# A rotary embedding whose halves are swapped by DMA and joined by GpSimd, in a transformer layer on eight cores

## The chip, the cores and the metric

The kernel runs on one Trainium2 chip, the same program on all 8 cores with different inputs. A core has TensorE (PE, matrix products), VectorE (DVE), ScalarE (ACT), GpSimd (POOL) and SyncE (SP, which here issues every DMA). Each runs its own instructions in order and waits on semaphores for the others. The metric is the device time in microseconds of the slowest core.

## The reference

One decoder layer in fp32 on x of shape (4, 256, 256): local attention with rotary embedding, a cross-attention stand-in, and a mixture of 32 experts. Only the attention matters here:

```python
x = x + attn(layernorm(x))        # then x + xattn(layernorm(x)), then x + ffn(layernorm(x))
# attn: H, HK, D = 16, 4, 128; windows of W = 128 tokens
q = dot(x, q_kernel); k = dot(x, k_kernel); v = dot(x, v_kernel)
def rotate_half(x): x1, x2 = split(x, 2, axis=-1); return concatenate([-x2, x1], axis=-1)
def apply_rope(u): return u * cos + rotate_half(u) * sin
q, k = apply_rope(q), apply_rope(k)
probs = softmax(where(mask, einsum(q, window of k) * scale, -1e30))
out = dot(einsum(probs, window of v), out_kernel)
```

## The kernel before, in words

Every core does the attention of all four batches and then its own 128 rows of the rest. The attention is 16 **steps** s (4 batches times 4 key heads). A step's products are made with the head dimension on the 128 partitions: K(s) is 128x256, and the four query heads come in two units, Q(s,0) and Q(s,1), of 128x512 each. Units land in turn in the two banks of `proj_ps`, in the order of `projection_units()`; a bank is given free by the semaphore `proj_free`. Every fourth step has two units V (values) and two units X (transposes of the normalised input of the next batch).

In fp32 accuracy a product is three matmuls of rounded parts, high and low: ScalarE copies the high half (`k_hi`, `q_hi`, `pt_hi`, `o_hi`, `v_hi`), and VectorE or, for `q_lo`, GpSimd subtracts it to get the low one.

The rotation swaps the halves of the partitions. In the kernel before ScalarE copies both halves crosswise from PSUM to `swap` (L857, L858), VectorE multiplies the bank by the cosine (L1109 for K, L1112 for Q; this frees the bank), GpSimd multiplies `swap` by the signed sine (L1533, L1537), and VectorE adds (L1129), which raises `rope_done`. ScalarE then makes `k_hi` and `q_hi`, VectorE `k_lo`, GpSimd `q_lo`, and TensorE the scores (L572 and three matmuls at L495).

The rest of a step: VectorE masks the scores and takes the row maximum (`maxima`, L1146, L1148), ScalarE takes exponentials with their sums (`exps`, L898), VectorE the reciprocals of the sums once all four heads are done (`inverse_sums`, L1171), GpSimd scales the probabilities in two pieces (`normalise` 0 and 1, L1564), TensorE transposes them (three pieces, L585), ScalarE and VectorE split the transposes, TensorE multiplies by the values (`o_ps`) and, two steps later, by the output weights (`project_out`, `acc_ps`).

The order is written by hand, per engine, in **turns**. Turn t of TensorE holds the scores of step t, the transposes of step t-1, the values of t-2, the output product of t-4, and K, Q(0) and Q(1) of step t+2, with Q(1) last. The other engines have turns of their own with the same number, and nothing keeps them abreast but the semaphores. In the turns 0 to 5 GpSimd also makes the low part of one weight piece (`lower_piece`, L1524) between its two `normalise`, and ScalarE the high part (`split_piece`, L833). Turns 3, 7 and 11 hold the V units.

`bridge(n)` issues n matmuls whose result nobody uses (L664), at places where TensorE waits. SyncE issues all loads of weights and inputs in the first 27 us, two expert chunks when `ctx_rounded` is raised, three when all projections are done, and three when the attention is over.

Of the kernel before, what the change touches and what calls it, by code (L numbers as in the profile page):

```python
# [79 lines left out]
def bass_decoder_layer(  # L80
# [23 lines left out]
    act_no = {u: n for n, u in enumerate([u for u in projection_units() if u[0] != "A" and u[:2] != ("X", 0)])}  # L104
# [11 lines left out]
    with ExitStack() as top:  # L116
        def sem(name):
            return top.enter_context(nc.semaphore(name))
# [52 lines left out]
        xnt_plain = sb(ctx, "xnt_plain", [P, CC, T], F32)  # L171
        ctx.close()
# [141 lines left out]
        rope_done = sem("rope_done")  # L314
        rope_hi = sem("rope_hi")
# [121 lines left out]
        with nc.Block() as block:  # L437

            @block.sync
            def _(sp):  # L440
# [8 lines left out]

                def load_chunk(c):  # L450
                    sp.dma_start(raw_chunk(c), expert_in[:, c * CHUNK_W:(c + 1) * CHUNK_W]
                                 ).then_inc(chunk_loaded[c], 16)
# [12 lines left out]
                sp.dma_start(ctx_raw[:], ctx_in).then_inc(ctx_loaded, 16)  # L465
# [3 lines left out]
                for name in OUTS:  # L469
                    load_piece(name)  # L470
                for b in range(2, B):
                    load_x(b)

                sp.wait_ge(ctx_rounded, 1)
                for c in range(EARLY_CHUNKS):
                    load_chunk(c)

                sp.wait_ge(proj_full, len(unit_no))
                for c in range(EARLY_CHUNKS, EARLY_CHUNKS + MIDDLE_CHUNKS):
                    load_chunk(c)  # L480
# [9 lines left out]
            def _(pe):  # L490
# [197 lines left out]
                for turn in range(18):  # L688
# [35 lines left out]
                    transposes(turn - 1, 2)  # L724
                    query(turn + 2, 1)
# [102 lines left out]
            def _(act):  # L828
# [153 lines left out]
                for turn in range(18):  # L982
# [33 lines left out]
                    key(turn + 2)  # L1016
# [4 lines left out]
                    query(turn + 2, 0)  # L1021
# [60 lines left out]
            def _(dve):  # L1082
# [9 lines left out]

                def proj(unit):
                    kind, which, t = unit
                    u = unit_no[unit]
                    bank = proj_ps[:, u % 2, :]
                    dve.wait_ge(proj_act, act_no[unit] + 1)
# [5 lines left out]
                    else:  # L1103
# [4 lines left out]
                        if kind == "K":  # L1108
                            nc.vector.tensor_tensor(k_rot[:, which % 2, :], bank[:, 0:T], cos_sb[:],  # L1109
                                                    ALU.mult).then_inc(proj_free, 1)  # L1110
                        else:
                            nc.vector.tensor_tensor(  # L1112
                                q_rot[:, :, which % 2, 2 * t:2 * t + 2, :].rearrange("p b a n -> p a b n"),
                                bank.rearrange("p (a b n) -> p a b n", a=2, b=TPB),
                                cos_sb[:].rearrange("p (b n) -> p b n", b=TPB).unsqueeze(1).to_broadcast([P, 2, TPB, W]),
                                                    ALU.mult).then_inc(proj_free, 1)
# [246 lines left out]
                for turn in range(22):  # L1363
# [14 lines left out]
                    if turn >= 1:  # L1378
                        rotate_query(turn + 1, 0)
# [19 lines left out]
                    if turn >= 1:  # L1399
                        rotate_query(turn + 1, 1)  # L1400
# [3 lines left out]
                    rotate_key(turn + 2)  # L1404
# [110 lines left out]
            def _(pool):  # L1515
# [24 lines left out]
                def key_times_sin(s):  # L1540
                    if 0 <= s < STEPS:
                        times_sin(("K", s, 0))

                def query_times_sin(s, t):
                    if 0 <= s < STEPS:
                        times_sin(("Q", s, t))

# [76 lines left out]
                key_times_sin(0)  # L1624
                query_times_sin(0, 0)
                query_times_sin(0, 1)
                query_low(0, 0)
                key_times_sin(1)
                query_times_sin(1, 0)
                query_low(0, 1)  # L1630
                query_times_sin(1, 1)
# [3 lines left out]
                key_times_sin(2)  # L1635
                first_rstd(4)
                query_times_sin(2, 0)
                for turn in range(20):
# [11 lines left out]
                    if turn >= 1:  # L1650
                        query_low(turn + 1, 1)
# [9 lines left out]
                    query_low(turn + 2, 0)  # L1661
                    if turn == 6:
                        pick_own()
                    if turn >= 3:
                        first_rstd(turn + 5)
                    query_times_sin(turn + 3, 0)
                    if turn != 15:
                        second_rstd(turn - 7)
                    if turn == 14:
# [94 lines left out]
```

## Time and profile before

| what | value |
|---|---|
| median of 3 runs | 285.26 us (285.21 to 286.9) |
| the profiled execution | 286.29 us |
| its span, slowest core (core 5) | 284.4 us; cores 281.7 to 284.4 us |
| PE, DVE, ACT, POOL busy | 93%, 83%, 76%, 69% of the span |
| granted TensorE clock | 0.999 to 1.0 on all cores |
| chain that ended last | PE 69%, DVE 10%, ACT 9% |

The span runs from the first to the last instruction of the core. Busy shares are averages over all stages. Times in the rows below are microseconds from the start of the span.

### The profile page before, as it was taken

To read this page: it belongs to the slowest core of one execution; us is meant where nothing else is said; L and a number is where in the kernel's file an instruction comes from. 1 tells how busy PE (TensorE), PEld (TensorE's weight loads), DVE (VectorE), ACT (ScalarE), POOL (GpSimd) and SP (SyncE) were. 2 spreads that over 40 slices of the span, in tenths; PEclk is the share of its full clock that TensorE was granted. 3 is DMA by queue.
4 is the path that set the end of the run, shared out by engine and by line. 5 is a ranking of instruction groups with operands and counts; after the bars stand their busy time and mean duration, and the time that the engine had idled before them with its cause. 6 is when DMAs were issued, how large, how long until landed. Compare 5 with 4: busy or idle time off the path is not lost.

```text
span 284.4 us, 5714 instructions; the slowest of 8 cores (281.7 to 284.4 us)
## 1 busy us (share of the span) xinstructions
PE 265.4 (93%) x1850; PEld 239.5 (84%) x1850; DVE 236.9 (83%) x647; ACT 217.5 (76%) x559; POOL 196.3 (69%) x161
## 2 busy tenths in 40 slices
PE   8677888799999999999989999999999989999996
PEld 4356568698999899899979999999999978879995
DVE  0558978899988899899999998989898695866983
ACT  1467699999989989697869896978978879148631
POOL 0047678989699895759678664678676849509970
PEclk9999999999999999999999999999999999999999
DMA  6999500000000000000008000000058000490000
GB/s 115 263 248 307 203 3 0 2 0 3 1 3 0 0 2 1 2 1 2 0 0 298 38 3 0 2 1 2 0 170 332 1 2 0 126 363 12 1 2 18
DMA packets 4780, 17.98 MB, mean 63 GB/s; under 512 B 912, under 2 KB 1808, under 8 KB 3600
## 3 DMA queue, kind: packets, MB, share of 16 engines
q1 hardware_dynamic: 4752, 17.63, 19.6%
q8 instruction: 15, 0.25, 0.3%
q14 instruction: 13, 0.11, 0.1%
HBM read 17.50 MB, written 0.13 MB: 62 GB/s over the span
## 4 chain that ended last, share of the span: by engine, by line
PE 69%; DVE 10%; ACT 9%; issue 4%; DMA 3%; SPq 2%; POOL 2%; DVEq 0%; ACTq 0%; POOLq 0%
PE proj_ps L495 17%; PE acc_ps L495 10%; PE o_ps L495 10%; PE score_ps L495 6%; PE pt_ps L585 6%; PE score_ps L572 4%; DMA proj_raw<-wq_in 3%; PE gate_ps L495 3%; PE gate_ps L737 3%; PE up_ps L495 3%; ACT probs L898 2%; PE acc L796 2%; DVE q_rot L1129 2%; ACT swap L857 1%; DVE q_rot L1112 1%
## 5 line engine op out<-in xcount | busy, mean ns | idle before, releaser
L898 ACT ACTIVATE probs<-probs,row_max 128x128 f32<-128x128 f32 (+1 forms) x128 | 57.4, 452 | 7.7 <-DVE row_max L1148 6.9
L1564 POOL TENSOR_TENSOR probs<-probs,row_inv 128x512 f32<-128x512 f32 (+1 forms) x32 | 47.9, 1499 | 9.0 <-DVE row_inv L1171 9.0
L1537 POOL TENSOR_TENSOR swap<-swap,sin_sb 128x512 f32<-128x512 f32 x32 | 45.9, 1436 | 9.6 <-ACT swap L858 9.5
L495 PE MATMUL proj_ps<-xnt_hi,proj_hi 128*128 128x256 f32 x150 | 43.8, 292 | 4.4 <-DVE k_rot L1109 1.6
L495 PE MATMUL proj_ps<-xnt_hi,proj_lo 128*128 128x256 f32 x150 | 42.4, 283 | 0.0
L495 PE MATMUL proj_ps<-xnt_lo,proj_hi 128*128 128x256 f32 x150 | 42.3, 282 | 0.0
L1129 DVE TENSOR_TENSOR q_rot<-q_rot,swap 128x512 f32<-128x512 f32 x32 | 38.5, 1206 | 0.0
L495 PEld LDWEIGHTS proj_ps<-xnt_hi,proj_hi 128*128 128x128 f32 x150 | 28.6, 191 | 6.2 <-DVE k_rot L1109 2.2
L495 PE MATMUL acc_ps<-out_hi,o_hi 128*128 128x256 f32 x120 | 33.8, 282 | 0.0
L495 PE MATMUL acc_ps<-out_lo,o_hi 128*128 128x256 f32 x120 | 33.6, 280 | 0.0
L495 PE MATMUL acc_ps<-out_hi,o_lo 128*128 128x256 f32 x120 | 33.5, 279 | 0.0
L1085 DVE TENSOR_TENSOR pt_lo<-pt_ps,pt_hi 128x512 fp32r<-128x512 f32 x48 | 32.7, 681 | 0.0
L1554 POOL TENSOR_TENSOR q_lo<-q_rot,q_hi 128x256 fp32r<-128x256 f32 x32 | 26.2, 820 | 8.4 <-ACT q_hi L888 8.3
L1533 POOL TENSOR_TENSOR swap<-swap,sin_sb 128x256 f32<-128x256 f32 x16 | 12.6, 789 | 25.9 <-ACT swap L858 20.6
L585 PE MATMUL pt_ps<-ident,probs 128*128 128x128 f32 x192 | 28.7, 273 | 1.5 <-DVE pt_lo L1085 1.3
L857 ACT ACTIVATE swap<-proj_ps 64x512 f32<-64x512 f32 (+1 forms) x48 | 25.2, 525 | 4.5 <-PE proj_ps L495 2.4
L495 PEld LDWEIGHTS proj_ps<-xnt_lo,proj_hi 128*128 128x128 f32 x150 | 28.6, 191 | 0.0
L495 PEld LDWEIGHTS proj_ps<-xnt_hi,proj_lo 128*128 128x128 f32 x150 | 28.6, 191 | 0.0
L572 PE MATMUL score_ps<-k_rot,q_rot 128*128 128x128 f32 x128 | 25.1, 277 | 3.5 <-DVE row_max L1148 1.9
L585 PEld LDWEIGHTS pt_ps<-ident,probs 128*128 128x128 f32 x192 | 23.1, 140 | 6.1 <-issue 1.5
L910 ACT ACTIVATE pt_hi<-pt_ps 128x512 fp32r<-128x512 f32 x48 | 27.9, 587 | 0.0
L1112 DVE TENSOR_TENSOR q_rot<-proj_ps,cos_sb 128x512 f32<-128x512 f32 x32 | 21.9, 684 | 5.9 <-ACT swap L858 5.7
(259 smaller groups left out, 838.9 us busy)
## 6 DMA issues: line engine op xcount, KB each, us to landing
raw_middle<-expert_in SPq DMA_DIRECT2D x3, 1152.0 KB, 10.8
raw_end<-expert_in SPq DMA_DIRECT2D x3, 1152.0 KB, 11.8
raw_early<-expert_in SPq DMA_DIRECT2D x2, 1152.0 KB, 8.7
proj_raw<-wq_in SPq DMA_DIRECT2D x4, 512.0 KB, 12.1
out_raw<-wo_in SPq DMA_DIRECT2D x4, 512.0 KB, 12.7
x_res<-x_in SPq DMA_DIRECT2D x4, 256.0 KB, 11.3
ctx_raw<-ctx_in SPq DMA_DIRECT2D x1, 1024.0 KB, 15.1
proj_raw<-wk_in SPq DMA_DIRECT2D x1, 512.0 KB, 8.0
```

The source lines that it names most:

```text
L495: last = nc.tensor.matmul(dst, a, b_, start=start and n == 0, stop=stop and n == 2, skip_group_check=skip)
L572: nc.tensor.matmul(bank[:, 0:W], q_rot[:, 0, s % 2, h, :], k_rot[:, s % 2, 0:W], start=True, stop=True)
L585: last = nc.tensor.transpose(pt_ps[:, m % 2, h * W:(h + 1) * W], probs[:, s % 2, h, c * W:(c + 1) * W], ident[:])
L857: nc.scalar.activation(swap[0:P // 2, j, 0:n], bank[P // 2:P, 0:n], ACT.Copy)
L898: last = nc.scalar.activation(p, p, ACT.Exp, bias=row_max[:, s % 2, h, blk:blk + 1], scale=-1.0, accum_out=row_sum[:, s % 2, h, blk:blk + 1])
L910: nc.scalar.activation(pt_hi[:, c, :], pt_ps[:, m % 2, :], ACT.Copy).then_inc(pt_hi_done, 1)
L1085: return nc.vector.tensor_tensor(dst, src, hi.bitcast(F32), ALU.subtract)
L1112: nc.vector.tensor_tensor(q_rot[:, :, which % 2, 2 * t:2 * t + 2, :].rearrange("p b a n -> p a b n"), bank.rearrange("p (a b n) -> p a b n ...
L1129: nc.vector.tensor_tensor(dst, dst, add, ALU.add).then_inc(rope_done, 1)
L1537: nc.gpsimd.tensor_tensor(v, v, sin_sb[:].unsqueeze(1).to_broadcast([P, 2, T]), ALU.mult).then_inc(rope_sin, 1)
L1554: nc.gpsimd.tensor_tensor(q_lo[:, s % 2, hs, :], q_rot[:, 1, s % 2, hs, :], q_hi[:, s % 2, hs, :].bitcast(F32), ALU.subtract).then_inc(q_l ...
L1564: nc.gpsimd.tensor_tensor(p, p, inv, ALU.mult).then_inc(prob_norm, 1)
```

## The change

From step 2 on (`BY_SCALAR = 2`) ScalarE no longer touches the rotation. VectorE waits for the product itself and multiplies the bank twice, by the cosine into `k_rot` or `q_rot` and by the sine into a new tile `turned`; the second multiplication frees the bank. SyncE then issues two DMAs which carry the halves of `turned` crosswise to `swap` (64 partitions each; 64 KB each for K, 128 KB each for Q), and GpSimd subtracts `swap` and raises `rope_done`. The subtractions of K, Q(0) and Q(1) of step t+2 stand in GpSimd's turn t behind both `normalise`, and both `q_lo` behind them; `first_rstd` moves ahead of them. ScalarE makes `q_hi` of both halves of the next step one behind the other, ahead of the exponentials of heads 2 and 3.

SyncE's order changes too: `wo1`, `wo2`, `wo3`, `ctx_in` and the first two expert chunks are issued between or behind the swaps, chunks in three parts, and chunk 1 to 4 once the last rotation is done. The unused matmuls go from 20 to 14: 2, 4 and 4 at the old first three places, 2 ahead of the scores of head 2 in turn 1, 2 ahead of Q(1) in turn 1; those of turn 2 are gone.

```diff
-BRIDGE_KEY, BRIDGE_QUERY, BRIDGE_TURN, BRIDGE_PROBS, BRIDGE_ROWS, BRIDGE_SCORES = 3, 4, 4, 3, 3, 3
+BRIDGE_KEY, BRIDGE_QUERY, BRIDGE_TURN, BRIDGE_SCORES, BRIDGE_LAST = 2, 4, 4, 2, 2
+BY_SCALAR = 2
...
+                def swap_halves(unit):
+                    kind, which, t = unit
+                    j, n = (0, T) if kind == "K" else (1 + t, 2 * T)
+                    sp.wait_ge(proj_free, freed(unit_no[unit]))
+                    sp.wait_ge(rope_done, 3 * (which - 1) + j + 1)
+                    sp.dma_start(swap[0:P // 2, j, 0:n], turned[P // 2:P, j, 0:n]).then_inc(swapped[j], 16)
+                    sp.dma_start(swap[P // 2:P, j, 0:n], turned[0:P // 2, j, 0:n]).then_inc(swapped[j], 16)
...
+                for s in range(BY_SCALAR, STEPS):
+                    for part, unit in enumerate((("K", s, 0), ("Q", s, 0), ("Q", s, 1))):
+                        swap_halves(unit)
+                        if s == 12:
+                            sp.wait_ge(ctx_rounded, 1)
+                            load_part(0, part)
+                    if s < 5:
+                        load_piece(f"wo{s - 1}")
+                    if s == 5:
+                        sp.dma_start(ctx_raw[:], ctx_in).then_inc(ctx_loaded, 16)
+                sp.wait_ge(rope_done, 3 * STEPS)
+                for c in range(1, EARLY_CHUNKS + MIDDLE_CHUNKS):
                     load_chunk(c)
...
                 def proj(unit):          # VectorE
+                    if kind in "KQ" and which >= BY_SCALAR:
+                        j = 0 if kind == "K" else 1 + t
+                        dve.wait_ge(proj_full, u + 1)
+                        dve.wait_ge(score_full, 4 * (which - 1))
+                        wait(dve, swapped[j], 32 * (which - BY_SCALAR))
+                        cosine(unit)
+                        if kind == "K":
+                            last = nc.vector.tensor_tensor(turned[:, 0, 0:T], bank[:, 0:T], sin_sb[:], ALU.mult)
...
+                        last.then_inc(proj_free, 1)
+                        return
...
+                def rotate(unit):        # GpSimd
...
+                    pool.wait_ge(proj_free, freed(unit_no[unit]))
+                    pool.wait_ge(swapped[j], 32 * (which - BY_SCALAR + 1))
...
+                    nc.gpsimd.tensor_tensor(dst, dst, turn_, ALU.subtract).then_inc(rope_done, 1)
...
                     normalise(turn, 1)
-                    query_times_sin(turn + 2, 1)
-                    key_times_sin(turn + 3)
+                    if turn >= 3:
+                        first_rstd(turn + 5)
+                    key_turned(turn + 2)
+                    query_turned(turn + 2, 0)
+                    query_turned(turn + 2, 1)
```

GpSimd's turns 0 and 1, in the kernel before. `proj_lo` is the low part of a weight piece, `probs` the scaling of a step's probabilities in two pieces.

```order
L1564 TENSOR_TENSOR probs<-probs,row_inv 128x4x128 [waits recip_done]
L1524 TENSOR_TENSOR proj_lo<-proj_raw,proj_hi 128x1024 [waits piece_high5]
L1564 TENSOR_TENSOR probs<-probs,row_inv 128x4x256 [waits recip_done]
L1537 TENSOR_TENSOR swap<-swap,sin_sb 128x512 [waits proj_act]
L1533 TENSOR_TENSOR swap<-swap,sin_sb 128x256 [waits proj_act]
L1554 TENSOR_TENSOR q_lo<-q_rot,q_hi 128x256 [waits rope_hi]
L1537 TENSOR_TENSOR swap<-swap,sin_sb 128x512 [waits proj_act]
L1564 TENSOR_TENSOR probs<-probs,row_inv 128x4x128 [waits recip_done]
```

The same stretch in the changed kernel.

```order
L1618 TENSOR_TENSOR probs<-probs,row_inv 128x4x128 [waits recip_done]
L1558 TENSOR_TENSOR proj_lo<-proj_raw,proj_hi 128x1024 [waits piece_high5]
L1618 TENSOR_TENSOR probs<-probs,row_inv 128x4x256 [waits recip_done]
L1588 TENSOR_TENSOR k_rot<-k_rot,swap 128x256 [waits swapped0,proj_free,rope_done]
L1588 TENSOR_TENSOR q_rot<-q_rot,swap 128x2x2x128 [waits swapped1,proj_free]
L1588 TENSOR_TENSOR q_rot<-q_rot,swap 128x2x2x128 [waits swapped2,proj_free]
L1608 TENSOR_TENSOR q_lo<-q_rot,q_hi 128x256 [waits rope_hi] x2
L1618 TENSOR_TENSOR probs<-probs,row_inv 128x4x128 [waits recip_done]
```

What raises `rope_done` for step 2 now stands behind the scaling of step 0; before, it was VectorE's addition, and GpSimd's multiplication for K stood a turn earlier.

ScalarE in turn 1, before, from the exponentials of step 1, head 0, on; the wait of `k_hi` is the one for K of step 2.

```order
L898 ACTIVATE probs,row_sum<-probs,row_max 128x256
L879 ACTIVATE k_hi<-k_rot 128x256 [waits rope_done]
L910 ACTIVATE pt_hi<-pt_ps 128x512 [waits pt_full]
L871 ACTIVATE xn<-x_res,shift,rstd 128x256 [waits proj_full,shift_ready]
L871 ACTIVATE xn<-x_res,shift,rstd 128x256
L833 ACTIVATE proj_hi<-proj_raw 128x1024 [waits piece_loaded2]
L898 ACTIVATE probs,row_sum<-probs,row_max 128x128 [waits score_max]
L898 ACTIVATE probs,row_sum<-probs,row_max 128x256
L888 ACTIVATE q_hi<-q_rot 128x256 [waits rope_done]
L857 ACTIVATE swap<-proj_ps 64x256 [waits rope_done,proj_full]
L858 ACTIVATE swap<-proj_ps 64x256
```

The same stretch in the changed kernel.

```order
L920 ACTIVATE probs,row_sum<-probs,row_max 128x256
L901 ACTIVATE k_hi<-k_rot 128x256 [waits rope_done]
L932 ACTIVATE pt_hi<-pt_ps 128x512 [waits pt_full]
L893 ACTIVATE xn<-x_res,shift,rstd 128x256 [waits proj_full,shift_ready]
L893 ACTIVATE xn<-x_res,shift,rstd 128x256
L855 ACTIVATE proj_hi<-proj_raw 128x1024 [waits piece_loaded2]
L920 ACTIVATE probs,row_sum<-probs,row_max 128x128 [waits score_max]
L920 ACTIVATE probs,row_sum<-probs,row_max 128x256
L910 ACTIVATE q_hi<-q_rot 128x256 [waits rope_done] x2
L920 ACTIVATE probs,row_sum<-probs,row_max 128x128 [waits score_max]
```

The copies to `swap` are gone and the second `q_hi` moved up; the place of `k_hi`, ahead of everything else of the turn but the first exponentials, is the same.

## Rows read from the trace of the kernel before

**Rows 1.** Chain that ended last: start us, us; K and Q(0) in turns 3, 4, 6, 8, 9
```profile
69.16 2.16 PE proj_ps L495 x18
...
81.33 2.16 PE proj_ps L495 x18
...
107.38 2.16 PE proj_ps L495 x18
...
134.66 2.16 PE proj_ps L495 x18
...
148.69 2.16 PE proj_ps L495 x18
```

**Rows 2.** Windows, turns 0 to 3: stretch and length, busy us per engine, clock
```profile
34.15:56.70 22.55, 18.67 (x134) 16.33 (x135) 18.94 (x59) 21.19 (x57) 18.89 (x16) 1.00 0.02 6
56.70:69.16 12.46, 12.34 (x86) 11.13 (x85) 12.20 (x34) 12.13 (x33) 11.19 (x9) 1.00 0.01 2
```

**Rows 3.** Groups by line and form: busy us, mean ns
```profile
L857 ACT ACTIVATE swap<-proj_ps 64x512 f32<-64x512 f32 x32 | 19.1, 596 | 1.7 <-PE proj_ps L495 0.6
```

**Rows 4.** Source lines on VectorE, duration ns min/median/max
```profile
L1112 DVE TENSOR_TENSOR q_rot<-proj_ps,cos_sb x32: 676/683/692, 18.0 to 208.1; 128x512 f32<-128x512 f32 x32
...
L1129 DVE TENSOR_TENSOR q_rot<-q_rot,swap x32: 675/1090/2316, 22.2 to 215.4; 128x512 f32<-128x512 f32 x32
L1129 DVE TENSOR_TENSOR k_rot<-k_rot,swap x16: 409/1005/1421, 18.6 to 205.3; 128x256 f32<-128x256 f32 x16
```

**Rows 5.** VectorE's timeline: K(2) by the cosine, reciprocals of steps 1 to 3
```profile
36.92 0.42 DVE L1109 TENSOR_TENSOR k_rot<-proj_ps,cos_sb 128x256 f32<-128x256 f32 x1
...
50.90 0.19 DVE L1171 RECIPROCAL row_inv<-row_sum 128x8 f32<-128x8 f32 x1
...
62.83 0.19 DVE L1171 RECIPROCAL row_inv<-row_sum 128x8 f32<-128x8 f32 x1
...
75.87 0.19 DVE L1171 RECIPROCAL row_inv<-row_sum 128x8 f32<-128x8 f32 x1
```

**Rows 6.** GpSimd's timeline, turns 0 and 1
```profile
37.09 0.69 POOL L1572 TENSOR_TENSOR rstd<-mean_var,minus_half 128x2 f32<-128x2 f32 x1 [0.35 <-DVE mean_var L1217]
...
47.17 0.73 POOL L1533 TENSOR_TENSOR swap<-swap,sin_sb 128x256 f32<-128x256 f32 x1
...
49.41 1.28 POOL L1537 TENSOR_TENSOR swap<-swap,sin_sb 128x512 f32<-128x512 f32 x1 [0.81 <-ACT swap L858]
51.17 1.04 POOL L1564 TENSOR_TENSOR probs<-probs,row_inv 128x512 f32<-128x512 f32 x1 [0.47 <-DVE row_inv L1171]
52.17 2.38 POOL L1524 TENSOR_TENSOR proj_lo<-proj_raw,proj_hi 128x1024 fp32r<-128x1024 f32 x1
...
55.19 1.90 POOL L1564 TENSOR_TENSOR probs<-probs,row_inv 128x1024 f32<-128x1024 f32 x1
```

**Rows 7.** ScalarE's timeline, turn 1
```profile
42.30 0.40 ACT L879 ACTIVATE k_hi<-k_rot 128x256 fp32r<-128x256 f32 x1
42.60 0.57 ACT L910 ACTIVATE pt_hi<-pt_ps 128x512 fp32r<-128x512 f32 x1
43.08 1.08 ACT L871 ACTIVATE xn<-x_res,shift,rstd 128x256 f32<-128x256 f32 x2
44.07 1.05 ACT L833 ACTIVATE proj_hi<-proj_raw 128x1024 fp32r<-128x1024 f32 x1
45.02 0.39 ACT L898 ACTIVATE probs<-probs,row_max 128x128 f32<-128x128 f32 x1
...
45.90 0.40 ACT L888 ACTIVATE q_hi<-q_rot 128x256 fp32r<-128x256 f32 x1
```

**Rows 8.** ScalarE's timeline, turn 16: first part of expert chunk 1
```profile
228.56 0.85 ACT L955 ACTIVATE high_early<-raw_early 128x768 fp32r<-128x768 f32 x1
```

**Rows 9.** DMA issues: KB each, median us to landing
```profile
raw_middle<-expert_in SPq DMA_DIRECT2D x3, 1152.0 KB, 10.8
...
out<-res SPq DMA_DIRECT2D x1, 128.0 KB, 1.7
```

More of the change, by code:

```diff
@@ L314, in bass_decoder_layer @@
         rope_done = sem("rope_done")
+        swapped = [sem(f"swapped{j}") for j in range(3)]
         rope_hi = sem("rope_hi")
@@ L468, in _ @@
                     sp.dma_start(dst[:], src).then_inc(late_loaded, 16)
[L469 to L479, printed above, removed]
+                load_piece("wo0")
+                load_x(2)
+                load_x(3)
+                for s in range(BY_SCALAR, STEPS):
[10 more added lines that the diff above has]
+                for c in range(1, EARLY_CHUNKS + MIDDLE_CHUNKS):
                     load_chunk(c)
@@ L724, in _ @@
                     transposes(turn - 1, 2)
+                    if turn == 1:
+                        bridge(BRIDGE_LAST)
                     query(turn + 2, 1)
@@ L1091, in lower_piece, with cosine @@
                     lower(w_flat(name, 1), w_raw(name), w_flat(name, 0)).then_inc(piece_low[n], 1)
+                def cosine(unit):
+                    kind, which, t = unit
+                    bank = proj_ps[:, unit_no[unit] % 2, :]
+                    if kind == "K":
+                        return nc.vector.tensor_tensor(k_rot[:, which % 2, :], bank[:, 0:T], cos_sb[:], ALU.mult)
+                    return nc.vector.tensor_tensor(
+                        q_rot[:, :, which % 2, 2 * t:2 * t + 2, :].rearrange("p b a n -> p a b n"),
+                        bank.rearrange("p (a b n) -> p a b n", a=2, b=TPB),
+                        cos_sb[:].rearrange("p (b n) -> p b n", b=TPB).unsqueeze(1).to_broadcast([P, 2, TPB, W]),
+                        ALU.mult)
                 def proj(unit):
@@ L1107, in proj @@
                         wait(dve, score_full, 4 * (which - 1))
[L1108 to L1116, printed above, removed]
+                        cosine(unit).then_inc(proj_free, 1)
                 def rotate(unit):
@@ L1538, in times_sin, with key_turned, query_turned @@
                                                 ALU.mult).then_inc(rope_sin, 1)
-                def key_times_sin(s):
-                    if 0 <= s < STEPS:
+                def rotate(unit):
+                    kind, which, t = unit
+                    j = 0 if kind == "K" else 1 + t
+                    if which == BY_SCALAR and kind == "K":
+                        pool.wait_ge(rope_done, 3 * BY_SCALAR)
+                    pool.wait_ge(proj_free, freed(unit_no[unit]))
+                    pool.wait_ge(swapped[j], 32 * (which - BY_SCALAR + 1))
+                    if kind == "K":
+                        dst, turn_ = k_rot[:, which % 2, :], swap[:, 0, 0:T]
+                    else:
+                        dst = q_rot[:, :, which % 2, 2 * t:2 * t + 2, :].rearrange("p b a n -> p a b n")
+                        turn_ = swap[:, j, :].rearrange("p (a b n) -> p a b n", a=2, b=TPB)
+                    nc.gpsimd.tensor_tensor(dst, dst, turn_, ALU.subtract).then_inc(rope_done, 1)
+                def key_turned(s):
+                    if s < BY_SCALAR:
                         times_sin(("K", s, 0))
-                def query_times_sin(s, t):
-                    if 0 <= s < STEPS:
+                    elif s < STEPS:
+                        rotate(("K", s, 0))
+                def query_turned(s, t):
+                    if s < BY_SCALAR:
                         times_sin(("Q", s, t))
+                    elif s < STEPS:
+                        rotate(("Q", s, t))
                 def query_low(s, t):
@@ L1661, in _ @@
                     query_low(turn + 2, 0)
+                    query_low(turn + 2, 1)
                     if turn == 6:
                         pick_own()
[L1664 to L1666 removed]
                     if turn != 15:
```

55 lines of the change are left out of this document (25 added, 30 removed).

## The prediction

> **What bounds the kernel now.** The first view is the chain that ended last. From 57 us on it is almost TensorE alone, and the starts of a turn's K and Q(0) show its pace: 69.16 to 81.33 is a full turn without V or X, 12.17 us of matmuls that follow one another without a wait [rows 1]. A change that relieves ScalarE, VectorE or GpSimd there is worth nothing, except where TensorE still waits. So the second reading is for such places, and there are four. Between 34.15 and 56.70 (turns 0 to 2) TensorE is busy for 18.67 of 22.55 us, and the unused matmuls are among the busy ones; ScalarE has 21.19 busy, so it is the fullest engine there, and in the next turn it has 12.13 and VectorE 12.20 of 12.46 [rows 2]. From 81.33 to 107.38 stand 26.05 us for two turns and two X units [rows 1], some 1.3 more than 2 x 12.17 and 0.4 for X. Turn 8 to 9 takes 14.03, from 134.66 to 148.69 [rows 1], so 1.8 too many. The rest of the loop keeps the pace, and in the tail the other engines are busy with expert chunks that the change only loads at other times. All in all 3.9 + 1.3 + 1.8 = 7.0 us of waits are to be had.
>
> **What leaves and what comes.** ScalarE loses two copies for each of 42 units. One for Q takes 596 ns [rows 3], so a step with two Q and a K (about two thirds of that) frees some 3.1 us. VectorE loses an addition for each unit and gets a second multiplication from PSUM. The addition reads two SBUF tiles and takes 675 to 2316 ns for Q, 1090 in the middle; the multiplication with one operand in PSUM takes 676 to 692 [rows 4]. Taking 0.65 each for the second multiplication and 1.1 for the addition, VectorE wins about 1.5 us a step, by the extremes nothing or 4. Yet the bank is freed later behind VectorE's start, by 0.6 for Q and 0.4 for K, and earlier by the 1.2 us of ScalarE's two copies. GpSimd changes a multiplication for a subtraction of the same size: 0.73 for K and 1.28 for Q [rows 6]; I take them unchanged, since shape and operands are the same but for a stride, and two blocks more of q_rot could cost at most the step to 1.5 us that contention costs elsewhere. Removing six unused matmuls gives nothing: they stood in waits.
>
> **The step that decides: K's subtraction.** Before, rope_done for K(t+2) came from VectorE's own turn t, and `k_hi` could run when ScalarE reached it: at 42.30 in turn 1 [rows 7]. Now it comes from GpSimd behind both `normalise` of step t and, in turns 0 to 5, behind a `lower_piece`. Queued behind `k_hi` on ScalarE are the transposes' split, the weight split, three of four exponentials, and both `q_hi`; the last exponentials release the reciprocal, and this releases GpSimd's next `normalise`. That is a loop. GpSimd's part, by start-to-start times: 0.25 from reciprocal to `normalise`, 1.0 for its first piece, 2.35 for the weight piece, 1.85 for the second, 0.7 for K: 6.15 us [rows 6]. ScalarE's part: `k_hi` 0.3, a split of 0.5 (two from turn 2 on, with `o_hi`), in turn 1 the normalisation 1.0, weights 0.95, exponentials of three heads at 0.9, two `q_hi` at 0.32: 6.1 in turn 1, 5.6 in turn 2 [rows 7]. With hand-overs of 0.1 to 0.2 a turn comes to about 12.
>
> Replayed from the trace: VectorE starts on K(2) at 36.92 as before [rows 5]; K twice, k_lo, Q(0) twice end at 39.3, and the first `normalise` starts at 39.6. K(2) is rotated at 39.6 + 1.0 + 2.35 + 1.85 + 0.7 = 45.5, so `k_hi` starts 3.2 us later than 42.30 although ScalarE now idles from 41.5. The reciprocal of step 1 comes at 45.5 + 6.1 + 0.3 = 51.9 against 50.90 [rows 5]. Turn 2: 51.9 + 6.15 = 58.05 for K(3), 5.6 + 0.2 more gives 63.9 against 62.83. TensorE meanwhile waits some 2 us ahead of the second X of turn 2 (VectorE holds Q(1)'s bank until the reciprocal is behind it), but the unused matmuls there are gone too, and K(4) starts at about 56.5, as it did (the stretch's end in [rows 2]). The 3.1 us of ScalarE have then been spent on waiting for GpSimd.
>
> Turn 3 has V. ScalarE's two `v_hi` stand behind `k_hi` of step 4, so at 63.9 + 6.15 = 70.05 K(4) is rotated, at 71.5 V's bank is free, and K(5) starts there instead of at 69.16. VectorE is late by that wait and reaches the reciprocal of step 3 at 78.9 (75.87 before), having two multiplications, two splits, three maxima and 1.6 us of statistics between. In turn 4 the two steps of `first_rstd` (0.69 and 0.2 [rows 6]) now also stand ahead of K: 78.9 + 6.15 + 0.9 = 86.0, and through `o_hi`, VectorE's splits and K(6) the bank for Q(1) comes at 89.7. From there 7.7 us of dense matmuls lead to K(7) at 97.5, and turn 5, in which VectorE has the 3 us of the context's maximum and Q(1)'s sine behind it, ends with K(8) at 112.1 instead of 107.38 [rows 1]: **4.7 us lost**. The bounds: were each hand-over 0.2 faster and VectorE's 1.5 us a step all on this path, the loss would be 1.5; with q_rot's subtraction at 1.5 us and hand-overs of 0.3, 6.5.
>
> From turn 6 on GpSimd has no weight piece. A loop is then 8.5 to 9 us under TensorE's 12.17, K(t+2) is rotated 1 to 3 us into turn t+1, and by the replay TensorE would first wait if that came 7 us into it. So the pace returns, and VectorE, lighter by 1.5 us, gives back most of turn 8's 1.8: **1.7 won** (0 to 2.2). In the tail, chunk 1 is now loaded only when the last rotation is done, near 213 plus the shift. With 3.5 us a chunk (1152 KB at the rate of three landing in a median of 10.8 us [rows 9]) and 2 us of latency chunk 1 is there at 218.5 and ScalarE wants it at 228.56 [rows 8]: hidden by 10 us, at cost nothing.
>
> **A rule against moving it to GpSimd.** The row says 0.73 for a 128x256 operation with two inputs on GpSimd and 0.41 for VectorE's fastest K addition [rows 4, 6]. The Trainium skill, GPSIMD Engine Reference, section Engine selection, calls GpSimd about twice as slow as VectorE for elementwise work with two inputs. By that factor K would take an estimated 0.82, and the loss 0.5 us more over five turns; by the row it stays at 4.7.
>
> **Sum.** 286.29 for the profiled execution + 4.7 - 1.7 = 289.3. The median of the runs is 1.03 below that execution, so 288.3. One per cent, about what a measurement of this kernel can tell from no change, is 2.85 us, so this stands at the edge.
>
> **Rivals.** (A) ScalarE's relief decides, and the kernel is faster: ScalarE was the fullest engine in turns 0 to 2 [rows 2], and if K's subtraction reaches ScalarE before it has nothing else to do, the waits go: 7.0 at most, with half of the first 3.9 left 5.0: 285.3 - 5 = 280.3. It holds if K is rotated less than about 1 us behind 42.30; against it stands GpSimd's own sum, 39.6 + 1.0 + 2.35 + 1.85 = 44.8 before it can begin on K. (B) The loop is late but VectorE's and the banks' gains eat it: loss 2, gain 2, so 285.3, no change. (C) The swap arrives late. The nearest row is 128 KB in 1.7 us [rows 9]; two of them one behind the other and their issue make 2.4 to 3.4. Q(1) of step t+2 is multiplied some 1.5 us into turn t+1 and subtracted at about 4.5, so up to 5 us a pair stays hidden; at the other end of the rows, 10 us as for big loads, each of 12 turns would lose 1 to 2 us: 300 and more. For it speaks that loads of 512 KB stand between swaps in steps 2 to 4. The Trainium skill, SBUF - State Buffer, "Can I just issue two DMAs to hit both halves?", says that two such DMAs serialise; with its fixed 2 us that is an estimated 3.2 us a pair, still under 5, so the sum is the same. (D) The clock. It was 1.00 in every stretch with gaps up to 1.5 us; now 2 us of wait in turn 2 stand without unused matmuls. If the grant fell to the lower level until the turn's end, its 4 us of matmuls would take twice as long: 292. (E) That the change doesn't do what it says is excluded by the order of both kernels, save that the first two steps keep the old way.
>
> **Chances.** The forecast (287 to 290.5) 0.42; A 0.23; B 0.20; C 0.07; D 0.08. Of the forecast's 0.42 some 0.25 lies above 288.1. Slower by over 1%: 0.25 + 0.07 + 0.08 = 0.40; within 1%: 0.17 + 0.20 = 0.37; faster: 0.23. The range 280 to 293.5 leaves out C and the lower half of A.
>
> **What would show it.** ScalarE idle ahead of `k_hi`, released by GpSimd's subtraction, in turns 1 to 5 (3 to 4 us in turn 1), and hardly from turn 7 on; reciprocals near 51.9, 63.9, 78.9; K(5) near 71.5 and K(8) near 112; turn 8 to 9 near 12.4; GpSimd not waiting for swaps; DVE busy some 20 us less, ACT some 45. I am wrong if K(2) is rotated before 43.5, if GpSimd waits for a DMA for more than 0.5 us a turn, or if the clock shows less than 1.00 before 60 us.

## The result, and the profile after

The changed kernel takes 289.78 us in the median (289.37 to 290.47, 4 runs), the kernel before 285.47 beside it (285.21 to 286.9, 4 runs): 1.0143 of the time before, interval 1.0102 to 1.0184. The profiled execution took 290.47 us, with a span of 288.7 us on its slowest core. Times here compare runs in which every core kept its TensorE clock; where an experiment had none, it is read on a core that kept it.

Sections 1 and 4 of the page after: busy time, and the chain that ended last.

```profile
PE 265.6 (92%) x1844; PEld 238.7 (83%) x1844; DVE 218.1 (76%) x647; ACT 172.0 (60%) x475; POOL 188.5 (65%) x161
...
PE 43%; DVE 15%; ACT 15%; POOL 13%; issue 8%; DMA 3%; SPq 2%; ACTq 0%; DVEq 0%; POOLq 0%
```

ScalarE is less busy by 45 us and VectorE by 19, as worked out, and the time is longer: TensorE has 43% of the chain instead of 69%. Where it leaves the chain is seen in the stretches from the K of one turn to that of the next, the windows that answer to [rows 2] (stretch and length, busy us and instructions of PE, its weight loads, DVE, ACT and POOL, granted clock, DMA share, GB/s).

```profile
34.48:56.65 22.17, 17.04 (x127) 15.37 (x128) 16.76 (x60) 12.48 (x40) 15.92 (x14) 1.00 0.33 80
56.65:71.59 14.94, 13.00 (x86) 11.01 (x84) 9.72 (x31) 9.70 (x29) 12.95 (x12) 1.00 0.46 114
71.59:84.09 12.50, 12.50 (x95) 11.80 (x96) 10.51 (x36) 7.41 (x24) 7.87 (x7) 1.00 0.33 72
84.09:96.97 12.88, 12.62 (x97) 11.69 (x96) 8.99 (x29) 8.01 (x25) 10.82 (x11) 1.00 0.40 123
96.97:111.12 14.15, 12.81 (x102) 12.02 (x100) 12.46 (x34) 10.65 (x32) 11.41 (x10) 1.00 0.18 42
111.12:138.31 27.19, 27.19 (x206) 25.66 (x204) 23.54 (x81) 16.59 (x54) 19.00 (x19) 1.00 0.23 53
138.31:165.81 27.50, 25.56 (x197) 23.67 (x196) 23.85 (x72) 15.30 (x51) 19.30 (x18) 1.00 0.20 46
```

ScalarE is no longer full in turns 0 to 2 (12.48 of 22.17 us), and the way from the K of turn 2 to that of turn 3 takes 14.94 us instead of 12.46. Up to turn 6 most of TensorE's waits go back to GpSimd, as the rows below show; between 111 and 138 us there is none, and between 138 and 166 TensorE is idle for about 2 us. ScalarE's timeline has `k_hi` in turns 1, 2, 4 and 8, with its wait; ahead of the first stand the exponentials behind which it was ready.

```profile
41.46 0.49 ACT L920 ACTIVATE probs<-probs,row_max 128x256 f32<-128x256 f32 x1
...
45.69 0.42 ACT L901 ACTIVATE k_hi<-k_rot 128x256 fp32r<-128x256 f32 x1 [3.64 <-POOL k_rot L1588]
...
58.03 0.42 ACT L901 ACTIVATE k_hi<-k_rot 128x256 fp32r<-128x256 f32 x1 [2.40 <-POOL k_rot L1588]
...
85.34 0.42 ACT L901 ACTIVATE k_hi<-k_rot 128x256 fp32r<-128x256 f32 x1 [4.28 <-POOL k_rot L1588]
...
152.35 0.42 ACT L901 ACTIVATE k_hi<-k_rot 128x256 fp32r<-128x256 f32 x1 [3.74 <-POOL k_rot L1588]
```

What it waited for in turn 1 is K's subtraction, at 44.92 in GpSimd's timeline.

```profile
39.72 1.04 POOL L1618 TENSOR_TENSOR probs<-probs,row_inv 128x512 f32<-128x512 f32 x1 [1.33 <-DVE row_inv L1210]
40.72 2.38 POOL L1558 TENSOR_TENSOR proj_lo<-proj_raw,proj_hi 128x1024 fp32r<-128x1024 f32 x1
43.06 1.90 POOL L1618 TENSOR_TENSOR probs<-probs,row_inv 128x1024 f32<-128x1024 f32 x1
44.92 0.74 POOL L1588 TENSOR_TENSOR k_rot<-k_rot,swap 128x256 f32<-128x256 f32 x1
```

K's subtraction needs 0.74 us, but 5.3 us of other work stand ahead of it, without a gap. TensorE's timeline shows where that arrives: the start of K(5), and of K(8).

```profile
71.59 0.39 PE L519 MATMUL proj_ps<-xnt_hi,proj_hi 128*128 128x256 f32 x1 [1.11 <-DVE v_lo L1104]
...
111.12 0.28 PE L519 MATMUL proj_ps<-xnt_hi,proj_hi 128*128 128x256 f32 x1
```

A table of such starts follows each change of order better than the total. From the K of turn 0 (34.15 us before, 34.48 after) the K of turn 6 is 73.07 us away before and 76.64 after, turn 8 to 10 takes 27.04 and 27.50, and turn 13 is 166.62 and 170.57 away. So 3.6 us are lost in turns 0 to 5, 0.5 in turns 8 to 10, 0.3 ahead of turn 0, and nothing elsewhere: 4.3 us, the difference of the spans (284.4 and 288.7). On the other seven cores the loss from turn 0 to 13 is the same, 3.9 to 4.1 us, but turn 0 begins there 0.1 to 2.3 us earlier than before, so the 0.3 ahead of it looks like scatter of the start.

### The profile page after: what moved, and what is told of

Its sections match the earlier page's. It is cut to its first block, busy times and chain, and to the rows that moved or that the text cites. A ratio compares the mean times of both kernels' runs of the same rounds, so it can differ in the third digit from the quotient of the medians.

```text
span 288.7 us, 5718 instructions; the slowest of 8 cores (284.7 to 288.7 us)
## 1 busy us (share of the span) xinstructions
PE 265.6 (92%) x1844; PEld 238.7 (83%) x1844; DVE 218.1 (76%) x647; ACT 172.0 (60%) x475; POOL 188.5 (65%) x161
## 4 chain that ended last, share of the span: by engine, by line
PE 43%; DVE 15%; ACT 15%; POOL 13%; issue 8%; DMA 3%; SPq 2%; ACTq 0%; DVEq 0%; POOLq 0%
PE proj_ps L519 10%; PE acc_ps L519 6%; PE o_ps L519 5%; POOL probs L1618 5%; ACT probs L920 5%; PE score_ps L519 4%; DMA proj_raw<-wq_in 3%; PE pt_ps L609 3%; PE gate_ps L519 3%; PE up_ps L519 3%; ACT o_hi L940 2%; PE score_ps L596 2%; PE acc L818 2%; PE gate_ps L759 2%; POOL out_lo L1558 2%
## 5 line engine op out<-in xcount | busy, mean ns | idle before, releaser
L1618 POOL TENSOR_TENSOR probs<-probs,row_inv 128x512 f32<-128x512 f32 (+1 forms) x32 | 46.8, 1474 | 19.6 <-DVE row_inv L1210 19.6
L1588 POOL TENSOR_TENSOR q_rot<-q_rot,swap 128x512 f32<-128x512 f32 x28 | 35.9, 1290 | 17.5 <-DMA swap<-turned 17.5
L1104 DVE TENSOR_TENSOR o_lo<-o_ps,o_hi 128x512 fp32r<-128x512 f32 x32 | 22.0, 686 | 22.1 <-ACT o_hi L940 22.0
L1608 POOL TENSOR_TENSOR q_lo<-q_rot,q_hi 128x256 fp32r<-128x256 f32 x32 | 25.5, 814 | 14.2 <-ACT q_hi L910 14.2
L1187 DVE CUSTOM_DVE_ANT_0 probs<-score_ps,mask_sb 128x256 f32<-128x256 f32 x64 | 26.7, 418 | 0.0
L932 ACT ACTIVATE pt_hi<-pt_ps 128x512 fp32r<-128x512 f32 x48 | 26.6, 591 | 0.0
L920 ACT ACTIVATION_READ_ACCUMULATOR probs<-probs,row_max 128x1 f32 x128 | 24.5, 191 | 0.0
```

Of the source, the lines that this page charges most:

```text
L920: last = nc.scalar.activation(p, p, ACT.Exp, bias=row_max[:, s % 2, h, blk:blk + 1], scale=-1.0, accum_out=row_sum[:, s % 2, h, blk:blk + 1])
L932: nc.scalar.activation(pt_hi[:, c, :], pt_ps[:, m % 2, :], ACT.Copy).then_inc(pt_hi_done, 1)
L1104: return nc.vector.tensor_tensor(dst, src, hi.bitcast(F32), ALU.subtract)
L1187: nc.vector.tensor_tensor_reduce(probs[:, s % 2, h, W:3 * W], bank[:, W:3 * W], mask_sb[:], -SCALE, 3e38, ALU.add, ALU.min, row_max[:, s % ...
L1588: nc.gpsimd.tensor_tensor(dst, dst, turn_, ALU.subtract).then_inc(rope_done, 1)
L1608: nc.gpsimd.tensor_tensor(q_lo[:, s % 2, hs, :], q_rot[:, 1, s % 2, hs, :], q_hi[:, s % 2, hs, :].bitcast(F32), ALU.subtract).then_inc(q_l ...
```

## The experiments

The columns are, on one core of each run at full clock or close to it (0.97 and more in the loop): from the K of turn 0 to that of turn 6, from turn 8 to 10, from turn 0 to 13, all in us; and the ratio to the kernel before, beside it on the same chip. In the kernel before and in the changed kernel the eight cores of the profiled run agree in these stretches within 0.15 us. In some of the experiments they don't, and there the text gives the spread.

| kernel | 0 to 6 | 8 to 10 | 0 to 13 | ratio (95%) |
|---|---|---|---|---|
| before | 73.07 | 27.04 | 166.62 | 1 |
| changed | 76.64 | 27.50 | 170.57 | 1.0143 (1.0102 to 1.0184) |
| K ahead | 71.88 | 25.79 | 165.50 | 0.9932 (0.9903 to 0.9961) |
| piece behind | 71.33 | 28.04 | 166.67 | 0.9960 (0.9928 to 0.9991) |
| context behind | 77.08 | 28.71 | 173.12 | 1.0168 (1.0126 to 1.0210) |
| no unused matmuls | 76.60 | 27.32 | 171.79 | 1.0172 (1.0129 to 1.0215) |
| both | 71.39 | 25.22 | 163.04 | none |
| swaps twice | 79.27 | 29.34 | 175.09 | none |
| both, ScalarE loaded | 77.28 | 26.99 | 171.70 | none |
| K(10) ahead in turn 8 | 76.66 | 27.62 | 170.71 | none |
| both, second q_hi late | 70.27 | 26.41 | 165.50 | 0.9969 (0.9948 to 0.9990) |
| bias later | 76.66 | 26.41 | 169.49 | 1.0082 (1.0051 to 1.0113) |

**K ahead.** GpSimd's turn:

```diff
                     normalise(turn, 0)
+                    key_turned(turn + 2)
...
                     normalise(turn, 1)
-                    key_turned(turn + 2)
```

> Only GpSimd's order changes: in every turn the subtraction of K stands right behind the first piece of the scaling, ahead of the weight piece, of the context's rounding and of the second piece. Theory (K waits in GpSimd's queue): K(2) is rotated near 41.3 instead of 44.9, ScalarE's wait ahead of k_hi in turns 1 to 5 falls from 2.4 to 4.3 us to under 1, the reciprocals come near 51, 63 and 76, K(8) starts at 107.5 to 108.5 (111.3 in the changed kernel, 107.4 before), turn 8 to 10 takes 1 us less, and the time is 284.8 to 286.3. Rival (the time is lost elsewhere: VectorE's second multiplication, the bank freed later, missing unused matmuls): K is early but K(8) stays above 110 and the time above 288.5.

ScalarE's timeline in turn 1 of this kernel:

```profile
40.18 0.49 ACT L920 ACTIVATE probs<-probs,row_max 128x256 f32<-128x256 f32 x1
40.58 0.18 ACT L920 ACTIVATION_READ_ACCUMULATOR probs<-probs,row_max 128x1 f32 x1
40.67 0.40 ACT L901 ACTIVATE k_hi<-k_rot 128x256 fp32r<-128x256 f32 x1
40.98 0.57 ACT L932 ACTIVATE pt_hi<-pt_ps 128x512 fp32r<-128x512 f32 x1
```

The wait is gone, and nowhere does ScalarE wait for K. From the K of turn 0 `k_hi` is 7.5 us away (8.2 before, 11.2 changed). 4.8 us come back up to turn 6 (4.3 to 4.8 on the eight cores), of 3.6 that were lost: more than the theory had, and 2.1% of the time against the changed kernel (0.9932 by 1.0143). This one beats both: 284.6 us in the median (10 runs), 0.7% under the kernel before. The theory's place is confirmed, its size was too small; the reading that with K early ScalarE's relief comes through is tested below (ScalarE loaded). Turn 8 to 10 takes 24.91 to 26.45 us by core.

**Piece behind.** `lower_piece` of turns 0 to 5 behind `key_turned`, the two scaling pieces together.

> Only the six weight pieces on GpSimd (2.4 us each, turns 0 to 5) move, from between the two pieces of the scaling to behind K's subtraction. Theory: K and ScalarE are 2.4 us earlier in turns 0 to 5, K(8) starts at 108 to 109.5, nothing changes from turn 6 on, and the time is 286.5 to 287.5, between the changed kernel and the one with K ahead of everything. Rival (elsewhere): above 288.5.

It does as much up to turn 6 as the edit before, more than expected: GpSimd's two pieces of scaling run without a gap, and K follows them.

```profile
38.00 2.90 POOL L1618 TENSOR_TENSOR probs<-probs,row_inv 128x512 f32<-128x512 f32 x2 [1.33 <-DVE row_inv L1210]
40.86 0.73 POOL L1588 TENSOR_TENSOR k_rot<-k_rot,swap 128x256 f32<-128x256 f32 x1
41.54 2.38 POOL L1558 TENSOR_TENSOR proj_lo<-proj_raw,proj_hi 128x1024 fp32r<-128x1024 f32 x1
```

So up to turn 6 only the weight piece was too much of all that stands ahead of K, 2.4 us a turn. Turn 8 to 10 is as late as in the changed kernel (27.51 to 28.04 us by core).

**Context behind.** In turn 8 alone `ctx_rounding()` goes behind `key_turned`, so the two pieces of the scaling stand together.

> Only turn 8 changes: GpSimd rounds the context behind K(10) instead of ahead of the second piece of the scaling. Theory (turn 8 to 10 lost its gain because the rounding delays K(10) and with it ScalarE by 3.7 us): the two turns take 26.3 to 27.0 us instead of 27.6 and the time falls by 0.5 to 1.3. Rival (VectorE's addition of the bias, 2.0 us beside the scaling, is what is late): under 0.3.

Neither: on the slowest core 28.71 us, 1.2 worse. VectorE's first step of that rounding now runs beside the joined scaling. Its timeline in this kernel, and behind it that of the kernel with K ahead:

```profile
143.41 1.83 DVE L1336 TENSOR_SCALAR ctx_raw<-ctx_raw,q_scale 128x512 f32<-128x512 f32 x1
145.27 0.85 DVE L1338 TENSOR_SCALAR ctx_raw<-ctx_raw 128x512 f32<-128x512 f32 x1
```

```profile
140.31 0.67 DVE L1336 TENSOR_SCALAR ctx_raw<-ctx_raw,q_scale 128x512 f32<-128x512 f32 x1
141.02 0.43 DVE L1338 TENSOR_SCALAR ctx_raw<-ctx_raw 128x512 f32<-128x512 f32 x1
```

VectorE comes to Q(10,1) 6.9 us behind the reciprocal of step 8 instead of 5.2, so its swap is issued later. All eight cores have this, yet turn 8 to 10 takes 26.97 to 29.14 us. What differs between them is GpSimd's wait for this swap: 1.38 to 1.40 us on the three cores with 26.97 to 27.28, and 2.58 to 3.35 on the five with 28.38 to 29.14. So the table's 28.71 is a late swap, in part this edit's own doing, and says little about the rounding ahead of K(10).

**No unused matmuls.** All five counts 0.

> All 14 unused matmuls are left out. Theory: they stand in waits and TensorE's granted clock does not need them: within 0.7 us of the changed kernel, clock 1.00 in every stretch. Rival (the clock falls in the waits of turns 0 to 2): less than 1.00 between 34 and 70 us and 1 to 4 us slower.

The windows of this kernel:

```profile
24.00:26.00 2.00, 2.00 (x12) 2.00 (x11) 1.03 (x2) 1.46 (x3) 1.63 (x3) 0.50 0.05 20
44.00:50.00 6.00, 3.85 (x31) 3.41 (x30) 3.42 (x9) 4.35 (x12) 4.35 (x5) 1.00 0.40 109
50.00:52.00 2.00, 2.00 (x12) 2.00 (x11) 0.99 (x3) 2.00 (x9) 1.17 (x2) 0.52 0.32 78
...
111.00:127.00 16.00, 16.00 (x112) 14.96 (x112) 12.13 (x38) 9.76 (x32) 9.01 (x8) 0.94 0.21 49
```

The rival's clock is there: about 0.5, the lower of the two levels, at 24 to 26 and at 50 to 52 us. Its price is not: turn 6 comes after 76.60 us, in the changed kernel after 76.64, since TensorE waits behind it anyway. The 1.2 us lost up to turn 13 come from stretches as the last row, at 0.94 in matmuls without a gap; by single microseconds this is 0.81 from 121 to 126 us and 1.00 ahead of 120. The kernel with K ahead shows it too (0.81 from 116 to 118 us). Cores 4 to 7, which kept 1.00 there, reach turn 13 after 170.50 to 170.56 us, as in the changed kernel, and the ratio is within that kernel's interval.

**The changed kernel again**, for the three beside it.

> The changed kernel as it is, on the chip on which the next three run: 1.010 to 1.018 of the kernel before, as in the result. It is the base for the three beside it.

Measured: 1.0129 (1.0074 to 1.0184).

**Both.** K ahead, and the piece behind the second scaling piece.

> The two edits that helped, together: K's subtraction right behind the first piece of the scaling in every turn, and the weight piece of turns 0 to 5 behind the second piece. Theory (both stood ahead of K, and in turn 8 the context's rounding too): turn 6 begins 70.5 to 71.5 us after turn 0 (76.6 in the changed kernel), turn 8 to 10 takes about 25.8 us (27.5), and the time is 5.5 to 7 us below the changed kernel, 0.987 to 0.992 of the kernel before. Rival (the first edit had it all): within 0.5 us of the kernel with K ahead alone, 0.993.

The starts are as expected, 71.39 and 25.22 us, and turn 13 comes 7.5 us earlier than in the changed kernel, 3.6 earlier than before. The time is not: 297.71 to 300.22 us in six runs. In each of them two to six cores were granted a mean clock of 0.89 to 0.90 and had spans of 291 to 298 us, while the others had 278.4 to 282.4.

**Both, again.**

> The kernel with both edits once more, since in every one of its runs so far some pair of cores ran at a granted clock of 0.90 from beginning to end of the loop, while its other cores had spans of 278 to 282 us. If that was the chip's state of the hour: 0.985 to 0.992 of the kernel before. If it is this kernel's own doing (its matmuls follow closer): again 296 to 300 us, with two or four cores at 0.90 and the rest near 280.

The second reading holds: 299.53 to 299.73 us in five runs. In the profiled one all eight cores slowed. The windows of its slowest core:

```profile
54.00:56.00 2.00, 2.00 (x20) 2.00 (x19) 2.00 (x8) 2.00 (x4) 2.00 (x1) 1.00 0.89 201
56.00:58.00 2.00, 2.00 (x17) 1.87 (x16) 2.00 (x4) 1.17 (x5) 2.00 (x3) 0.97 0.46 180
58.00:60.00 2.00, 2.00 (x14) 1.80 (x13) 2.00 (x7) 1.21 (x6) 2.00 (x3) 0.81 0.14 33
...
120.00:200.00 80.00, 80.00 (x533) 76.10 (x532) 60.67 (x190) 42.23 (x132) 47.75 (x46) 0.81 0.25 60
...
216.00:220.00 4.00, 4.00 (x31) 3.69 (x30) 2.71 (x9) 2.46 (x7) 2.37 (x4) 0.98 0.35 80
```

From 58 to 216 us TensorE is granted 0.81 and is idle for only 0.13 us. So the order with the shortest loop is not the faster kernel.

**Swaps twice.** In `swap_halves`, ahead of the real pair, and with it a wait of SyncE: the pairs of Q(1) are issued only once those of Q(0) have landed.

```diff
+                    sp.dma_start(unread[0:P // 2, at:at + m], turned[P // 2:P, j, 0:m]).then_inc(swapped[j], 16)
+                    sp.dma_start(unread[P // 2:P, at:at + m], turned[0:P // 2, j, 0:m]).then_inc(swapped[j], 16)
```

> The changed kernel, with a second pair of DMAs for each unit ahead of the real one, into a tile that nobody reads (94% of the bytes for Q), and GpSimd waits for all four: each swap comes 1 to 2 us later. Theory (the swap is hidden, GpSimd's wait for Q(1) is not on the path): GpSimd waits for DMAs 10 to 25 us more in all, and the time grows by less than 1.5 us. Rival (rival C of the prediction: the swap's delay is near its limit): 1 us and more in each of 12 turns, 8 us or more.

The waits of this kernel (engine, line, released by: total us, times, longest), on a core at 0.99, and behind them the same lines of the changed kernel:

```profile
POOL q_rot L1596 <- DMA swap<-turned: 36.7, 17, 3.9
...
ACT q_hi L918 <- POOL q_rot L1596: 23.2, 10, 3.9
```

```profile
  DMA swap<-turned: 17.5, 11
...
  ACT q_hi L910: 3.4, 4
```

GpSimd waits 19 us more, as the theory said, but it is not free: 4.5 us up to turn 13 on this core, some 0.3 a turn, and 4.3 to 7.6 on the eight. Between the two, then. The slowest core's span is 12 us longer, of which 4.7 stand between turns 0 and 13; the rest lies behind them, where it was granted 0.81 from 230 us on. The swap of the changed kernel is hidden by less than this edit adds, and for Q(1) that can be more than one pair, since SyncE stood 30 us in the added wait.

**Both, ScalarE loaded.** Three pairs of `activation(unread, sin_sb, Copy)` a step.

> The kernel with both edits, and ScalarE gets copies back of the size and count that it lost (six a step, from the sine table into a tile that nobody reads, in the places of old; they hold no bank). It prices ScalarE's relief alone. Theory (the relief is what fills the waits once K is early): 1 to 3 us slower than the kernel with both edits, most of it in turns 0 to 5 and in turns 8 to 10. Rival (what was gained over the kernel before is VectorE's or the banks'): within 0.5 us of it.

8.7 us slower up to turn 13 instead of 1 to 3 (8.4 to 10.9 on the eight cores), 5.9 of it before turn 6. ScalarE is busy there as it was in the kernel before (68.22 of 73.07 us). Windows of this kernel, then of the one with both edits:

```profile
32.38:109.66 77.28, 68.56 (x500) 63.78 (x501) 62.05 (x189) 68.39 (x187) 59.73 (x50) 0.97 0.34 86
```

```profile
33.95:105.34 71.39, 66.26 (x500) 61.79 (x501) 61.43 (x189) 49.16 (x149) 59.79 (x50) 1.00 0.36 92
```

So the relief is worth more than the whole gain: without it this order reaches turn 13 5.1 us later than the kernel before. Of the 5.9 us before turn 6, 2.3 are longer matmuls (68.56 busy instead of 66.26, at 0.97) and 3.6 are waits, so part of the price is the clock's. ScalarE is only as busy as in the kernel before and yet the loop is longer; what each place of the copies costs was not taken apart.

**K(10) ahead in turn 8.**

> The changed kernel with one row moved in one turn: in turn 8 K(10) is subtracted right behind the first piece of the scaling, ahead of the context's rounding and the second piece, which keep their order. Theory (the rounding ahead of K(10) ate the gain of turn 8): turns 8 to 10 take 25.3 to 26.2 us instead of 27.5, the loop up to turn 6 stays as in the changed kernel, and cores at full clock have spans 1.3 to 2.0 us shorter than 286.7. Rival (VectorE and the bias addition): 27.2 to 27.6, no change.

On the slowest core it misses: 27.62 us. VectorE's timeline there has what stayed, the late reciprocal and the long addition, and GpSimd's what came in K's place, a wait for the swap of Q(10,1) that holds up ScalarE's `q_hi` and the exponentials behind it:

```profile
156.86 0.20 DVE L1210 RECIPROCAL row_inv<-row_sum 128x8 f32<-128x8 f32 x1 [2.36 <-ACT probs L920]
157.34 0.69 DVE L1104 TENSOR_TENSOR o_lo<-o_ps,o_hi 128x512 fp32r<-128x512 f32 x1 [0.28 <-ACT o_hi L940]
157.95 0.41 DVE L1300 TENSOR_SCALAR xn_own<-x_own,mean_var_own,rstd_own 128x256 f32<-128x256 f32 x1
158.39 2.00 DVE L1311 TENSOR_TENSOR x_own<-x_own,bias_sb 128x256 f32<-128x256 f32 x1
```

```profile
153.33 1.29 POOL L1588 TENSOR_TENSOR q_rot<-q_rot,swap 128x512 f32<-128x512 f32 x1 [1.53 <-DMA swap<-turned]
```

The other cores show that the theory was half right. Where GpSimd did not wait for this swap (cores 0 and 2), turn 8 to 10 takes 26.78 and 26.73 us, 0.7 to 0.8 less than in the changed kernel; with waits of 0.84, 1.12, 1.15, 1.26, 1.47 and 1.53 it takes 26.94, 27.25, 27.27, 27.40, 27.58 and 27.62. From 0.84 us on, each microsecond of this wait costs one. The kernel with K ahead does the same (0.76 us and 25.70, 1.50 and 26.45). On cores 0 and 1 the pair was issued at the same 148.33 us of their spans and landed at least 1.3 us apart; why is not shown.

**Second q_hi late.** In the kernel with both edits `query_high(turn + 1, 1)` goes back behind `pt_half(turn - 1, 1)`.

> The kernel with both edits, and ScalarE's second q_hi back in its old place, behind both exponentials and the transposes' split. Theory (Q(1)'s subtraction waits for its swap and holds up the exponentials behind it): ScalarE waits less ahead of exponentials and q_hi, and cores at full clock gain up to 1 us on 280.1. Rival (its place matters for the scores of the next turn): 0 to 1.5 us slower.

Both at once: 1.1 us gained up to turn 6, then 2.4 lost from 6 to 8 and 1.2 from 8 to 10, so 2.5 in all, more than either reading had. Its ratio, 0.9969, is still under the kernel before, since here the clock stays: in ten of eleven runs every core has a mean of 0.98 or more.

**Bias later.**

```diff
-                    nc.vector.tensor_tensor(x_own[:], x_own[:], bias_sb[:], ALU.add)
...
                     query(turn + 2, 0)
+                    if turn == 12:
+                        nc.vector.tensor_tensor(x_own[:], x_own[:], bias_sb[:], ALU.add)
                     inverse_sums(turn)
```

> The changed kernel with one instruction of VectorE moved: the addition of the bias to x_own, from turn 9, where it took 2.00 us beside GpSimd's second scaling piece, to turn 12, ahead of the reciprocal, where GpSimd idles. Theory (that addition, not GpSimd's order in turn 8, is what turn 8 to 10 lost): it takes 0.4 to 0.5 us there, the second X of turn 10 waits for less than 0.3 us instead of 1.26, turn 8 to 10 takes 25.9 to 26.4 us instead of 27.5, and the loop up to turn 8 stays. Rival (the late exponentials behind q_hi set it): 27.2 or more.

It takes 0.42 us there, no X waits, and turn 8 to 10 takes 26.41 us, 1.1 less (1.0 to 1.5 on the eight cores). One instruction in the wrong place was worth at least 1.0 us of 288.

## Why the prediction was right, and where it was not

It said 288.3 us within 280 to 293.5, slower likeliest; 289.78 was measured. That the two are so close is in part luck: the loss up to turn 6 was forecast at 4.7 us and is 3.6 to 3.9, and turn 8 to 10 was to gain 1.7 us and loses 0.5, and the two errors partly cancel.

**K's subtraction.** The replay held step by step: K(2) rotated at 45.66 (45.5 said), reciprocals of steps 1 to 3 at 51.80, 63.64 and 78.14 (51.9, 63.9, 78.9), K(5) at 71.59 (71.5), the second X of turn 2 waiting 1.85 us (2), K(8) at 111.28 in the chain (112.1) against 107.38 [rows 1]. The loss is 3.9 us for 4.7, of which 0.3 arose before turn 0. K ahead and piece behind show that this row of GpSimd is the cause. GpSimd's subtractions have medians of 0.74 and 1.29 us, as in [rows 6]: of the two prices for K the row's was right, the 0.82 estimated from the factor of the Trainium skill, GPSIMD Engine Reference, section Engine selection, too high.

**The gain of turn 8** is the step that failed. Turn 8 to 9 takes 12.41 us, as said (12.4), so 1.6 were won. But turn 9 to 10 then takes 15.09 us, where it took 13.00. The prediction let the gain stand. It looked at no instruction of VectorE's turn 9, and not at the rounding of the context that stands ahead of K(10) in GpSimd's turn 8; of the four places with waits that it announces it names three. Bias later gives 1.1 of these 2.1 back: the addition had stood in a gap of GpSimd's, where it took 0.43 us, and now falls beside the second scaling piece and takes 2.00. The kernel with K ahead, where it took 0.84, gets to 25.79. For the remaining 1.0 in the changed kernel the trace shows a wait of 0.64 us for `o_lo`, which stands behind the late `k_hi` (152.35, in the rows above). K(10) ahead alone brings back 0.7 to 0.8 us on the two cores on which the swap of Q(10,1) was in time, and nothing on the two on which GpSimd waited about 1.5 us for it. So K(10)'s place is shown to cost 0.7 to 0.8 us, with a late swap behind it that can cost as much; that it adds up with the bias to the whole 2.1 was not run.

**GpSimd not waiting for swaps**: wrong, and by the prediction's own sign (more than 0.5 us a turn): it waits 17.5 us for them in 11 places, all for Q and from 112 us on. In the changed kernel this is harmless (TensorE is dense from 111 to 138 us, and turn 8 to 10 takes 27.48 to 27.54 us on all cores, with a wait for Q(10,1) of 0.61 us or with none), but the margin is small, where the prediction saw up to 5 us a pair: in the changed kernel run again a wait of 0.87 us goes with 27.82; and once K(10) is early, as in K ahead and K(10) ahead, the same wait is on the path.

**The rivals.** A asked for K less than 1 us behind its old place, and this is what K ahead does: the time falls under the kernel before, to 0.9932 of it, some 2 us, where A had 5. ScalarE's relief is real (ScalarE loaded), and the change buried it under one row of GpSimd's order. C did not come in the changed kernel, but it limits the kernels with K early. D's mechanism appears without the unused matmuls, at no cost up to turn 6. The tail was as said: from turn 13's K to the end nothing was lost, with chunk 1 loaded in time.

## What to carry to other kernels

When work moves to an engine with slack, look at what stands ahead of it in that engine's queue and at what is queued behind its reader: ScalarE waited 3.64 us for 0.74 us of work, and one row moved turned 1.4% slower into 0.7% faster. A stretch won is only kept if the next turn's instructions don't fall beside other ones than before, so replay one turn further than the gain. And follow starts of turns beside the total, which a clock can hide, and on all cores, not on the slowest alone: K(10) ahead looks like a miss on one core and gains 0.8 us on another.

## What the runs showed of the hardware

**VectorE beside GpSimd.** The addition of two SBUF tiles of 128x256 took 0.42 us with GpSimd idle, 0.84 beside K's subtraction, and 2.00 beside the second scaling piece. In the changed kernel it begins at 159.53 and ends at 161.53, GpSimd's pair of scalings at 161.25:

```profile
158.28 2.97 POOL L1618 TENSOR_TENSOR probs<-probs,row_inv 128x512 f32<-128x512 f32 x2 [0.87 <-DVE row_inv L1210]
```

```profile
159.53 2.00 DVE L1311 TENSOR_TENSOR x_own<-x_own,bias_sb 128x256 f32<-128x256 f32 x1
```

It ends 0.28 us behind the scaling, which looks like waiting for GpSimd's instruction to end, not like sharing. The Trainium skill, SBUF — State Buffer, section SBUF: two separate sides, says this of a VectorE operation with two SBUF inputs: one of the two engines holds the shared ports for its whole instruction and the other is blocked. The traces agree.

**A third clock.** Beside 1.00 and about 0.5, TensorE was granted 0.81 from 58 to 216 us in the profiled run of the kernel with both edits. In all its eleven runs at least two cores had a mean near 0.90, in five of them one pair such as 0 and 1 alone. The kernel before, hardly less dense (12 of 12 us busy between 80 and 92 us), kept 1.00 in most runs. Shorter stretches at 0.81 stand in other kernels: 121 to 126 us without the unused matmuls, and from 230 us on in swaps twice. The changed kernel run again had cores 2 and 3 at a mean of 0.90 in three of six runs. The Trainium skill, TensorE: Matmul & The Clock Gate, section Seeing it yourself, has a limit on current that takes a whole die to 13/16 while three or more of its cores run dense matmuls. The value agrees with 0.81; that it takes the whole die does not, and that all-core dense matmuls run under it does not hold for the changed kernel's profiled run. What in the order of both edits brings it on is open. One experiment narrows it: with the second `q_hi` late the loop is denser up to turn 6 (70.27 us instead of 71.39) and takes 3.6 us more from turn 6 to 10, and ten of eleven runs kept the clock, on the same chip on which the kernel with both edits lost it five times in five.
